# Attention outputs turned by transfers instead of TensorE, with wide reciprocals on VectorE

### What does this kernel compute?

```python
q = layernorm(q_x, ln_q_g, ln_q_b) @ Wq.T           # q_x: 4 x 1024 x 256
kv = layernorm(kv_x, ln_kv_g, ln_kv_b) @ Wkv.T      # kv_x: 4 x 77 x 256
# 16 heads of 16
attn = softmax(einsum('bhqd,bhkd->bhqk', q, k) * 16 ** -0.5)
out = einsum('bhqk,bhkd->bhqd', attn, v)            # heads joined to 256
x = q_x + out @ Wo.T + bo
x = x + silu(x @ W1.T + b1) @ W2.T + b2             # 1024 inner features
```

### What does the change do?

For all chunks but the first, both turns go. As soon as a tile of `o_raw` is stored, two transfers take its odd partitions (the sums, each repeated 16 times) to `inv_all` and its even ones (the values) to `o_all`, in space of the hidden layer. For this the values and the ones are packed alternately instead of in runs of 16. VectorE then takes the reciprocal of all 128x512 copies of the sums and multiplies, in two halves. The order on TensorE, ScalarE and VectorE is laid anew around it, two of the four splits of the hidden layer (`split_h`) stand later, and GpSimd adds the second bias one round later. The first chunk keeps the turns.

```diff
-        v_ones = sb("v_ones", [NK, H, 2, HD])
+        v_ones = sb("v_ones", [NK, H, HD, 2])
+        inv_all = h_full[:, 4:6, :]
+        o_all = h_full[:, 6:8, :]
 # SyncE
+            def gather_o(c, j):
+                t, part = j // 2, j % 2
+                sp.wait_ge(S["o_raw_ready"], upto(c, QT, j + 1))
+                sp.dma_start(inv_all[HALF * part:HALF * part + HALF, t, :], o_raw[1:P:2, j, :]
+                             ).then_inc(sums_loaded[t], 16)
+                sp.dma_start(o_all[HALF * part:HALF * part + HALF, t, :], o_raw[0:P:2, j, :]
+                             ).then_inc(o_loaded[t], 16)
             def part1(core, down, nxt):
+                    gather_o(core, 0)
+                    gather_o(core, 1)
             def part2(tail, front, up, new_batch):
+                    gather_o(tail, 2)
+                    gather_o(tail, 3)
 # ScalarE, part2
+                    o_hi(0)
+                    silu(2, 3)
+                    o_hi(1)
+                    silu(4, 5)
+                    act.wait_ge(S["o_lo_ready"], upto(tail, KT, KT))
+                    silu(6, 7)
 # VectorE
+            def invert_sums(c, t):
+                dve.wait_ge(sums_loaded[t], beyond_first(c, 32, 32))
+                dve.reciprocal(inv_all[:, t, :], inv_all[:, t, :]).then_inc(S["inv_ready"], 1)
+            def scale_o(c, t):
+                dve.wait_ge(o_loaded[t], beyond_first(c, 32, 32))
+                dve.wait_ge(S["inv_ready"], beyond_first(c, KT, t + 1))
+                dve.tensor_tensor(o_all[:, t, :], o_all[:, t, :], inv_all[:, t, :], ALU.mult
+                                  ).then_inc(S["o_scaled"], 1)
             def part1(core, down, nxt):
+                if down is not None:
+                    split_h(down, 2)
             def part2(tail, front, up, new_batch):
+                    invert_sums(tail, 0)
+                    scale_o(tail, 0)
+                    split_h(up, 0)
+                        queries_lo(front, PROJ, t)
+                    o_lo(0)
+                    find_max(front, 0)
+                    invert_sums(tail, 1)
+                    scale_o(tail, 1)
+                    find_max(front, 1)
+                    o_lo(1)
+                    find_max(front, 2)
+                    add_o(tail)
+                    find_max(front, 3)
+                    turned_max(front)
+                    split_h(up, 1)
+                    x2_lo(tail)
 # TensorE, part2
-                turn_o(0, 1)
-                up_tiles(1)
-                turn_o(2, 3)
...
-                            last = turn(BANK[AB[k]][:, q * P:(q + 1) * P], o_nat[:, q, k * P:(k + 1) * P])
...
+                turn_x(front, TURNED, 0)
+                values(tail, 3)
+                turn_x(front, TURNED, 1)
+                up_tiles(0, 1)
+                project_q(front, PROJ)
+                up_tiles(2, 3)
+                scores(front, 0, new_batch)
+                up_tiles(4)
+                scores(front, 1, new_batch)
+                up_tiles(5)
+                scores(front, 2, new_batch)
+                up_tiles(6)
+                project_o()
+                scores(front, 3, new_batch)
+                up_tiles(7)
+                turn_max(front)
+                turn_x2()
```

More of the change, by code:

```diff
@@ L55, in first, with beyond_first @@
 def first(c):
-    return isinstance(c[0], int) and c == (0, 0)
+    return c is not None and isinstance(c[0], int) and c == (0, 0)
+def beyond_first(c, n, k):
+    return upto(step(c, -1), n, k)
 def upto(c, n, k=0):
@@ L75, in sem, with f32 @@
             return es.enter_context(nc.semaphore(name))
+        def f32(ap):
+            return ap.bitcast(F32)
         wq = [sb(f"wq_{s}", [P, KT, D], F32R) for s in ("hi", "lo")]
@@ L113, in build @@
         neg_max = sb("neg_max", [P, QT, H], F32R)
-        neg_max_t = sb("neg_max_t", [H, C], F32R)
+        neg_max_t = sb("neg_max_t", [H, C], F32R)[:]
         probs = sb("probs", [P, PTR, 2, C])
@@ L157, in build @@
             x2t_ps x2_hi_ready x2_lo_ready x2b_ready h_ps h_full_ready h_hi_ready h_lo_ready
-            y_ps y_ready""".split()
+            y_ps y_ready inv_ready o_scaled""".split()
         S = {n: sem(n) for n in names}
         x_loaded = [sem(f"x_loaded_{u}") for u in range(2)]
+        sums_loaded, o_loaded = ([sem(f"{n}_{t}") for t in range(KT)] for n in ("sums_loaded", "o_loaded"))
         out_stored = [sem(f"out_stored_{u}") for u in range(2)]
@@ L166, in build @@
         SPLITS = ((0, 0), (0, 1), (1, 0))
-        def f32(ap):
-            return ap.bitcast(F32)
         def stacked(r):
@@ L187, in second @@
             return c is not None and isinstance(c[0], int) and c == SECOND
[L189 to L196, removed]
         def phases(eng, part1, part2):
@@ L226, in _ @@
             sp.dma_start(w2_raw, w2T).then_inc(S["w2_loaded"], 16)
-            def part1(core, down, nxt):
+            def gather_o(c, j):
[5 more added lines that the diff above has]
+                             ).then_inc(o_loaded[t], 16)
+            def part1(core, down, nxt):
+                if core is not None and not first(core):
+                    if second(core):
+                        sp.wait_ge(S["w2_lo_ready"], 1)
+                    gather_o(core, 0)
+                    gather_o(core, 1)
                 if down is not None:
@@ L241, in part2 @@
             def part2(tail, front, up, new_batch):
+                if tail is not None and not first(tail):
+                    gather_o(tail, 2)
+                    gather_o(tail, 3)
                 if front is None:
@@ L263, in part2 @@
                 sp.wait_ge(S["mt_ready"], upto(front, 1, 1))
-                sp.dma_start(f32(q_stack[3:P:8, :, :]), f32(neg_max_t[:]).unsqueeze(1).broadcast_to([H, NP, C])
+                sp.dma_start(f32(q_stack[3:P:8, :, :]), f32(neg_max_t).unsqueeze(1).broadcast_to([H, NP, C])
                              ).then_inc(S["q_stack_loaded"], 16)
@@ L367, in part2 @@
             def part2(tail, front, up, new_batch):
-                if tail is not None:
-                    _, u = tail
-                    pool.wait_ge(S["x2t_ps"], upto(tail, KT, KT))
+                if up is not None:
+                    _, u = up
+                    pool.wait_ge(S["x2t_ps"], upto(up, KT, KT))
                     pool.tensor_tensor(x2[u][:], x2[u][:], b2_row[:].unsqueeze(1).broadcast_to([P, QT, D]),
@@ L388, in place_values @@
             def place_values(b):
-                act.activation(v_ones[:, :, 0, :],
+                act.activation(v_ones[:, :, :, 0],
                                v_all[:, bass.ds(b, 1), :].rearrange("k o (h d) -> k (o h) d", d=HD), ACT.Copy
@@ L474, in silu, with o_hi @@
                                        bias=par[:, B1 + f:B1 + f + 1]).then_inc(S["h_full_ready"], 1)
+                def o_hi(k):
+                    act.wait_ge(S["o_scaled"], beyond_first(tail, KT, k + 1))
+                    act.activation(xt[0][:, k, :], o_all[:, k, :], ACT.Copy).then_inc(S["o_hi_ready"], 1)
                 if front is not None and not second(front):
@@ L480, in part2 @@
                     queries_hi(front, PROJ)
-                silu(2)
                 if front is not None and new_batch:
@@ L485, in part2 @@
                     place_values(front[0])
-                if tail is not None:
+                if first(tail):
                     for k in range(KT):
@@ L489, in part2 @@
                         act.activation(xt[0][:, k, :], BANK[AB[k]], ACT.Copy).then_inc(S["o_hi_ready"], 1)
-                silu(3, 4, 5, 6, 7)
+                    silu(2, 3, 4, 5, 6, 7)
+                elif tail is not None:
+                    o_hi(0)
[4 more added lines that the diff above has]
+                    silu(6, 7)
+                else:
+                    silu(2, 3, 4, 5, 6, 7)
                 if tail is not None:
@@ L546, in turned_max @@
                 dve.wait_ge(S["mt_ps"], upto(c, 1, 1))
-                dve.tensor_copy(neg_max_t[:], TURNED[0][0:H, :]).then_inc(S["mt_ready"], 1)
+                dve.tensor_copy(neg_max_t, TURNED[0][0:H, :]).then_inc(S["mt_ready"], 1)
             dve.wait_ge(S["ctx_mv"], B)
@@ L628, in part2, with add_o @@
             def part2(tail, front, up, new_batch):
[L629 to L664, removed]
+                def add_o(tail):
                     i, u = tail
@@ L674, in part2, with o_lo @@
                                           xs[u][:, q, :], ALU.add).then_inc(S["x2_ready"], 1)
-                maxima("projected")
-                maxima("residual")
-                maxima("end")
-                if front is not None:
+                def o_lo(k):
+                    dve.wait_ge(S["o_hi_ready"], upto(tail, KT, k + 1))
+                    dve.tensor_tensor(xt[1][:, k, :], BANK[AB[k]] if first(tail) else o_all[:, k, :],
+                                      f32(xt[0][:, k, :]), ALU.subtract).then_inc(S["o_lo_ready"], 1)
@@ new lines, in x2_lo @@
```

(114 more changed lines are left out.)

### Where does the old version spend its time?

One profiled execution on the slowest core, in us unless ns is written; L12 is line 12 of the kernel. 1 busy time (PEld: TensorE's weight loads), 2 busy tenths in 40 slices (PEclk: granted clock), 3 DMA queues, 4 the chain that ended last, 5 costly groups with the idle time before them and its releaser, 6 DMA issues.

```text
span 383.6 us, 6252 instructions
## 1 busy us (share of the span) xinstructions
PE 366.9 (96%) x2422; PEld 287.4 (75%) x2422; DVE 258.2 (67%) x443; ACT 171.7 (45%) x224; POOL 80.9 (21%) x71
## 2 busy tenths in 40 slices
PE   7988976899999999999999999999999999999996
PEld 6754564388868986788768885788758985789896
DVE  4982583688847886588857885688847891764351
ACT  3566313843555345644545255544455255431220
POOL 7579003500330024200320025101220020002000
PEclk9999998999999999999999999999999999999999
DMA  7772423035201630143201720143111520100101
GB/s 265 273 205 48 101 64 82 3 82 138 27 2 56 168 82 2 56 100 119 27 12 48 211 30 0 55 119 107 22 54 24 144 27 2 55 2 0 56 0 56
DMA packets 19365, 28.06 MB, mean 73 GB/s; under 512 B 2395, under 2 KB 11407, under 8 KB 19087
## 3 DMA queue, kind: packets, MB, share of 16 engines
q1 hardware_dynamic: 18048, 25.75, 25.4%
q10 hardware_dynamic: 1039, 1.37, 1.0%
q0 software_dynamic: 256, 0.63, 0.6%
HBM read 7.93 MB, written 4.19 MB: 32 GB/s over the span
## 4 chain that ended last, share of the span: by engine, by line
PE 82%; DVE 7%; ACT 4%; DMA 3%; SPq 2%; issue 1%; POOL 0%; ACTq 0%; POOLq 0%
PE ps L840 23%; PE ps L804 23%; PE ps L818 8%; PE ps L693 8%; PE ps L954 6%; PE ps L719 5%; PE ps L864 5%; PE ps L733 3%; DMA q_stack<-neg_max_t 2%; SPq L256 2%; ACT probs L455 2%; DVE xt_lo L659 1%; DMA o_raw<-in_ctx 1%; DVE neg_max L541 1%; DVE x2t_lo L685 1%
## 5 line engine op out<-in xcount | busy, mean ns | idle before, releaser
L455 ACT ACTIVATE probs<-ps 77x1024 f32<-77x1024 f32 x64 | 61.6, 1018 | 53.1 <-PE ps L864 53.0
L473 ACT ACTIVATE h_full<-ps,par 128x512 f32<-128x512 f32 x64 | 44.0, 689 | 83.7 <-PE ps L804 83.7
L840 PE MATMUL ps<-w_hi,h_hi 128*128 128x256 f32 x256 | 75.2, 294 | 0.1
L840 PE MATMUL ps<-w_hi,h_lo 128*128 128x256 f32 x256 | 72.1, 282 | 0.0
L840 PE MATMUL ps<-w_lo,h_hi 128*128 128x256 f32 x256 | 72.0, 281 | 0.0
L372 POOL TENSOR_TENSOR x<-x,b_row 128x1024 f32<-128x1024 f32 x8 | 20.4, 2553 | 210.8 <-PE ps L693 210.8
L840 PEld LDWEIGHTS ps<-w_hi,h_hi 128*128 128x128 f32 x256 | 48.2, 188 | 17.8 <-issue 17.5
L541 DVE TENSOR_REDUCE neg_max<-ps 128x8 fp32r<-128x616 f32 x64 | 48.0, 793 | 8.2 <-PE ps L733 8.1
L596 DVE TENSOR_TENSOR h_lo<-h_full,h_hi 128x1024 fp32r<-128x1024 f32 x32 | 51.7, 1615 | 1.1
L840 PEld LDWEIGHTS ps<-w_lo,h_hi 128*128 128x128 f32 x256 | 48.2, 188 | 0.0
L840 PEld LDWEIGHTS ps<-w_hi,h_lo 128*128 128x128 f32 x256 | 48.2, 188 | 0.0
(11 more groups left out here) (91 smaller groups left out, 532.9 us busy)
## 6 DMA issues: line engine op xcount, KB each, us to landing
q_stack<-qt_hi SPq DMA_DIRECT2D x64, 128.0 KB, 2.6
x<-in_x SPq DMA_DIRECT2D x8, 512.0 KB, 3.9
q_stack<-qt_lo SPq DMA_DIRECT2D x32, 128.0 KB, 2.6
out<-x SPq DMA_DIRECT2D x7, 512.0 KB, 2.8
q_stack<-neg_max_t SPq DMA_DIRECT2D x8, 256.0 KB, 4.3
h_full<-in_w1T SPq DMA_DIRECT2D x1, 1024.0 KB, 7.4
h_full<-in_w2T SPq DMA_DIRECT2D x1, 1024.0 KB, 9.3
probs<-in_wkvT ACTq DMA_DIRECT2D x1, 512.0 KB, 5.8
```

The costliest lines, as they stand in the source:

```text
L455: act.activation(probs[0:NK, g % PTR, :, :], PAIR[g % 2][0:NK], ACT.Exp, scale=SCALE).then_inc(S["exp_ready"], 1)
L473: act.activation(h_full[:, f, :], BANK[CD[f % 2]], ACT.Silu, bias=par[:, B1 + f:B1 + f + 1]).then_inc(S["h_full_ready"], 1)
L840: last = pe.matmul(BANK[CD[s]][:, q * D:(q + 1) * D], h[a][:, f, (2 * s + q) * P:(2 * s + q + 1) * P], w2[w][:, f, :], start=(f == 0 and q ...
```

### What were the times without the change?

| | |
|---|---|
| time, median of 3 (lowest, highest) | 388.09 us (385.17, 388.25) |
| profiled execution, its span | 385.33 us, 383.6 us |
| TensorE (PE) busy | 366.9 us (96%), 2422 matmuls and turns |
| VectorE (DVE) busy | 258.2 us (67%), 443 instructions |
| ScalarE (ACT) busy | 171.7 us (45%) |
| GpSimd (POOL) busy | 80.9 us (21%) |
| chain that ended last | PE 82%, DVE 7%, ACT 4%, DMA 3% |
| granted TensorE clock, mean | 0.996 |

### What happened to the run time?

Run time went up by 6.1%.

The changed kernel takes 413.35 us (median of 4, 406.93 to 416.76), the kernel before 386.63 us beside it: a ratio of 1.061 (95% interval 1.042 to 1.080). The ratio compares the fast runs alone, 412.91 and 406.93 us of the changed kernel, and the profiled execution at 413.78 us is one of the two slow ones, at the same mean clock of 0.954 as the run at 412.91 us. The kernel is slower, and by more than the range of the prediction allowed.

The account below looks back on a forecast made before the run. TensorE, busy for 96% of the span, was taken to set the time. Five middle rounds at 6.5 us in all and perhaps 2 us for the ends gave 388 + 8, about 396 us, range 382 to 407 us.

Parts of the forecast that it names:

- The price of the reciprocal: On VectorE, per block: a reciprocal of 512 elements per row should take about 3.4 us, two 6.8 us.
- The rival that the short one's excess was a fixed cost: On VectorE: a wide reciprocal takes some 0.8 us, no wait arises, 371 us; chance of faster by over 1%: 0.18.
- The place of the wait: In a middle round TensorE, done with two more MLP tiles, waits some 3.5 us for the second maxima.
- The length of a middle round: The round shown ends near 225.4 instead of 224.1, 1.3 us longer; five such rounds give 6.5 us.
- The two ends: The round after the first, with fewer tiles to hide behind, and the last one: perhaps 2 us more.
- The saving on TensorE: 24 turns fewer per block of queries save 2.4 us, about 17 us for the seven changed blocks.

### Why was the prediction right in direction and wrong in size?

The main cause of the slowdown is the second of the two wide reciprocals in each block of queries. VectorE runs it between taking the first and the second score maxima, and TensorE waits for it: with both reciprocals replaced by copies the kernel took 374.82 us instead of 413.35, and with the second alone replaced a middle round took 41.14 us instead of 46.17. Part of the cost is that the granted clock falls at that wait: with TensorE kept busy through it the kernel took 398.26 us.

- **The price of the reciprocal: right.** It was forecast at 3.4 us from the reciprocal of 16 elements in the kernel before (250 ns, 0.1 us above a copy) and measured 3.34 us; one of 256 elements took 1.74 us. The slope is (3343 - 1744) / 256 = 6.25 ns per element. Copies out of PSUM took 1.05 ns per element (148 ns for 2 elements, 686 for 512), and a copy of 512 in place 0.42 us in all. The rival that the short one's excess was a fixed cost, which would have given 371 us, fell with that.
- **The place of the wait: right; its length: 0.8 us too long.** The forecast put it ahead of the third scores, some 3.5 us long with the first reciprocal hidden. The trace has 2.74 us there, and the first costs 0.4 us of a middle round. The forecast let the third scores begin when both instructions that take the second maxima had ended; in the trace they begin at 227.78 us, when the first of the two had (from 226.93 us, 792 ns each).
- **The length of a middle round: this is the step that failed.** The forecast counted TensorE's work behind the wait at full speed and came to 1.3 us more per round. In the changed kernel the granted clock fell to 0.50 at each such wait, the work behind it ran at that level for most of 3.4 to 6.8 us, and a round takes 46.17 us against 42.71 before: 3.5 us more. With TensorE turning the identity through the wait, and so at a mean clock of 0.995, it takes 44.05 us: 1.34 us more. So the fall of the clock costs 2.1 us in each of five rounds and 15.1 us over the kernel (413.35 against 398.26 us); without it the time lies within the forecast's 382 to 407 us. The spread of the runs shows it too: 406.93 us at a mean clock of 0.966, 416.76 at 0.934. The Trainium skill (Advanced Engine Details and Errata, Clock Domains) says that on trn2 the TensorE array clock is gated to 1.2 GHz when idle; this case's windows agree, at 0.50 of full speed behind the wait. That 1.34 us is so near to the forecast 1.3 is partly luck: the reciprocals cost 3.29 us of a round with the clock held (44.05 - 40.76) where a wait of 3.5 was put, and a round without them is 1.95 us shorter than before where 2.4 was put.
- **The two ends: too small.** The round after the first and the last one were put at 2 us more together. With the clock held they take 0.9 us (39.37 against 38.51) and 5.1 us (79.91 against 74.86, from the last copy of the turned maxima to the end). Even with both reciprocals copied the end is 1.7 us longer than before. There the two later splits of the hidden layer bind: TensorE waits 2.8 us for them in the last rounds, where it waited for none before. Most of the rest comes from the second reciprocal, without which the end takes 76.93 us, by another way: ScalarE's copy of the divided values waits for it, and the activations that TensorE's next tiles wait for stand behind that copy. In all, with the clock held the kernel takes 14.0 us more than the 384.25 us of the kernel before beside it, where 8 were forecast; 398.26 us is near the 396 forecast also because the forecast started from 388 us.
- **The saving on TensorE: right in work, too large in time.** 24 turns were put at 2.4 us per block, about 17 us in all; the 0.12 us named for one turn does not fit the 0.8 us for eight. With both reciprocals copied TensorE is busy for 350.4 us instead of 366.9, but the span is only 11.1 us shorter (383.6 to 372.5), and a middle round 42.71 - 40.76 = 1.95 us. The rest went into new waits, among them the 2.8 us for the later splits, and about 0.2 us in each round for the last maxima ahead of their turn.

In the last round, from timelines of ScalarE and of TensorE in the changed kernel, the waits behind the second reciprocal:

```profile
362.92 0.63 ACT L497 ACTIVATE xt_hi<-h_full 128x512 fp32r<-128x512 f32 x1 [4.06 <-DVE h_full L644]
```

```profile
364.18 1.22 PE L870 MATMUL ps<-x2t_hi,w_hi 128*128 128x512 f32 x2 [3.25 <-ACT h_full L491]
```

One of the later splits, from a timeline of VectorE, and TensorE's wait for it:

```profile
331.98 3.31 DVE L628 TENSOR_TENSOR h_lo<-h_full,h_hi 128x1024 fp32r<-128x1024 f32 x1
```

```profile
335.35 0.39 PE L906 MATMUL ps<-w_hi,h_hi 128*128 128x256 f32 x1 [1.00 <-DVE h_lo L628]
```

The split of the second pair of hidden tiles, done in mid-round before, now stands here, next to GpSimd's addition of the second bias (331.59 to 334.21 us), and takes 3.31 us instead of about 1.23. In the middle rounds the addition has moved away from the splits, and the mean of all splits falls from 1615 to 1291 ns; 10 us of VectorE time come back that way, but no wait of TensorE hung on them.

### What carries over to other kernels?

A wait of the bounding engine has two prices: its length, and the clock of the work behind it; here 23.4 us, with the little that the first reciprocal costs, and 15.1 us. Before turning a division of a few sums per row into one over repeated copies, price it per element: 6.25 ns against 1.05 ns for a copy out of PSUM outweighed 24 turns on TensorE. Of two equal reciprocals the one that stood early in VectorE's order cost 0.4 us per middle round and the one between two maxima 5.0 us; that the second would be as cheap elsewhere was not tried.

### What was not expected of the hardware?

- In the changed kernel's profiled execution the granted clock fell at each of the six waits of 2.74 to 2.82 us for the second maxima, and at the one of 3.25 us in the last round; with the reciprocals at half width it did not fall behind the waits there, of up to 1.2 us. It stayed low for some 6.8 us in one round and 3.4 us in the next, so that rounds of 46.5 and 45.6 us take turns.
- Work without use in the wait, 24 turns in 2.78 us and 28 in the last round, makes the kernel 15.1 us faster.
- With the second reciprocal copied the clock also fell behind waits of 0.88 and 0.45 us, in the profiled execution, and stayed at 0.50 from 65 to 82 us. The wait of 1.57 us for the low part of the turned residual of the first chunk, shortly before 60 us, was followed at once by a fall of 3.4 us in the kernel before, in the changed one and with half width, and by none at once with the second or both reciprocals copied or with the wait filled. A short wait is therefore no safe one; what sets it apart stays open.
